# Fewer warm-up products, a strip in halves, D added by VectorE, and loads in another order

**Trace summary.** One profiled execution on the slowest core, in us unless ns is written; L12 is line 12 of the kernel. 1 busy time (PEld: TensorE's weight loads), 2 busy tenths in 40 slices (PEclk: granted clock), 3 DMA queues, 4 the chain that ended last, 5 costly groups with the idle time before them and its releaser, 6 DMA issues.

```text
span 208.5 us, 4394 instructions
## 1 busy us (share of the span) xinstructions
PE 190.8 (91%) x1063; PEld 166.4 (80%) x1063; DVE 168.1 (81%) x368; ACT 120.9 (58%) x354; POOL 90.3 (43%) x144
## 2 busy tenths in 40 slices
PE   0049999999999999899999999999999999999994
PEld 0037999999999899787888888888888888888883
DVE  3985598789799976877999978788888878888662
ACT  2798974343736446237767656657566565656530
POOL 4850000001356778085564645546455464545500
PEclk9999999999999999999999999999999999999999
DMA  5973999999999999983767666677776676765324
GB/s 141 400 310 105 377 410 409 409 413 406 412 411 407 409 407 422 339 262 105 257 238 247 217 207 228 214 201 224 213 222 204 216 229 201 218 200 186 103 101 151
DMA packets 21520, 56.46 MB, mean 271 GB/s; under 512 B 3266, under 2 KB 3970, under 8 KB 21250
## 3 DMA queue, kind: packets, MB, share of 16 engines
q1 hardware_dynamic: 18002, 47.55, 62.2%
q0 software_dynamic: 2560, 8.39, 13.3%
q10 hardware_dynamic: 944, 0.36, 0.7%
HBM read 45.64 MB, written 10.65 MB: 270 GB/s over the span
## 4 chain that ended last, share of the span: by engine, by line
PE 87%; DMA 6%; DVE 4%; POOL 1%; issue 1%; DVEq 0%
PE z_ps L932 26%; PE y_ps L971 20%; PE k_ps L971 20%; PE z_ps L959 7%; DMA strip<-k_pad 5%; PE y_ps L904 3%; PE y_ps L998 2%; PE y_ps L997 2%; PE k_ps L998 2%; PE k_ps L997 2%; PE k_ps L913 1%; DMA par<-params 1%; PE y_ps L1020 1%; PE k_ps L1020 1%; PE y_ps L981 1%
## 5 line engine op out<-in xcount | busy, mean ns | idle before, releaser
L932 PE MATMUL z_ps<-xp,strip 128*128 128x512 f32 (+3 forms) x384 | 63.4, 326 | 0.3 <-DMA strip<-k_pad 0.3
L932 PEld LDWEIGHTS z_ps<-xp,strip 128*128 128x128 f32 x384 | 59.3, 196 | 4.3 <-DMA strip<-k_pad 0.4
L417 POOL DMA_INDIRECT b_hl<-b_tab,b_idx x32 | 37.7, 1178 | 15.3 <-issue 8.5
L412 POOL CAST ag<-a_hl 128x128 fp32r x64 | 23.3, 367 | 41.0 <-PE z_ps L959 30.4
L971 PE MATMUL y_ps<-w_hi,xp 128*128 128x512 f32 x120 | 39.5, 390 | 0.0
L971 PE MATMUL k_ps<-w_hi,xp 128*128 128x512 f32 x120 | 39.5, 390 | 0.0
L550 ACT ACTIVATE ag<-a_hl 128x64 fp32r x128 | 25.6, 249 | 20.5 <-issue 20.3
L462 ACT ACTIVATE xp<-z_all 128x512 fp32r<-128x512 f32 x32 | 19.7, 627 | 19.7 <-PE z_ps L932 18.2
L741 DVE TENSOR_TENSOR xp<-z_all,xp 128x512 fp32r<-128x512 f32 x32 | 26.5, 827 | 5.3 <-ACT xp L462 5.2
L971 PEld LDWEIGHTS y_ps<-w_hi,xp 128*128 128x128 f32 x120 | 22.5, 188 | 4.3
L971 PEld LDWEIGHTS k_ps<-w_hi,xp 128*128 128x128 f32 x120 | 22.5, 188 | 4.2
(11 more groups left out here) (138 smaller groups left out, 239.4 us busy)
## 6 DMA issues: line engine op xcount, KB each, us to landing
strip<-k_pad SPq DMA_DIRECT2D x31, 512.0 KB, 7.9
z_all<-x_conv SPq DMA_DIRECT2D x16, 512.0 KB, 8.5
x_t<-x_tile SPq DMA_DIRECT2D x32, 256.0 KB, 2.8
out<-a_raw SPq DMA_DIRECT2D x31, 256.0 KB, 2.4
a_raw<-a_t SPq DMA_DIRECT2D x2, 512.0 KB, 8.3
x_t<-b_rows SPq DMA_DIRECT2D x2, 512.0 KB, 8.8
w_sb<-w_t SPq DMA_DIRECT2D x2, 512.0 KB, 10.0
b_tab<-b_hl SPq DMA_DIRECT2D x1, 1024.0 KB, 10.1
```

Source lines behind the costliest of these rows:

```text
L412: last = g.tensor_copy(ag[:, s, :, :, q, :].rearrange("p c e r -> p e c r"), src)
L417: g.indirect_dma_start(out=b_hl[:, t % BS, :].bitcast(F32), out_offset=None, in_=b_tab, in_offset=bass.IndirectOffsetOnAxis(ap=b_idx[:, t: ...
L932: last = nc.tensor.matmul(z_ps[:, h % ZS, m * P:L], strip[:, h % SS, m * P:(m + 1) * P, t], xp[:, h % XS, 0:LC - m, e, :], start=(n == 0), ...
```

**Starting point.**

| | us |
|---|---|
| median of 3 runs | 210.38 (210.12 to 210.66) |
| profiled execution, own time | 210.57 |
| its span | 208.5 |
| TensorE busy | 190.8 (91%) |
| VectorE busy | 168.1 (81%) |
| ScalarE busy | 120.9 (58%) |
| GpSimd busy | 90.3 (43%) |
| head products (L932) on the chain that ended last | 26% of the span by the page |
| strip transfers on that chain | 5% |
| DMA, mean | 271 GB/s |

**Computes.**

```python
# x: (128, 32, 512) f32; batch row b, head h, position l
K = 2 * einsum('hn,hnl->hl', Ct, exp(dtA * arange(512))).real       # 64 states for each head
y = causal_convolution(x, K) + x * D[:, None]                       # by FFT in the reference
x = x + where(arange(512) < length[b], y, 0)                        # length: 78 to 453
A, Bw = lora_A_w[ids], lora_B_w[ids]                                # 32 adapters of rank 16
x = x + (x @ base_weight.T + base_bias + (x @ A.T) @ Bw.T)          # width 512
```

**Modification.** The last pair of x for the convolution is loaded with strip 25 instead of 24, W's second half with strip 27 instead of 26. There are 12 warm-up products ahead of group 1 and none behind it. Strip 1 is loaded in two halves, as strip 0 was. For groups 2 and 3 TensorE makes no product with D; VectorE adds D to the first lag in PSUM (`k_first_lag`), and ScalarE waits for it. Tile 2's x is loaded ahead of the two stores of B's tables, and the bias last. ScalarE brings tile 0's h down ahead of rounding tile 2's x, and VectorE masks tile 0's h ahead of tile 2's remainder.

```diff
-X_AT = {7: 8, 10: 9, 13: 10, 15: 11, 18: 12, 20: 13, 22: 14, 24: 15}
+X_AT = {7: 8, 10: 9, 13: 10, 15: 11, 18: 12, 20: 13, 22: 14, 25: 15}
-A_AT, B_AT, W_AT = {9: 0, 12: 1}, {17: 0, 19: 1}, {24: 0, 26: 1}
+A_AT, B_AT, W_AT = {9: 0, 12: 1}, {17: 0, 19: 1}, {24: 0, 27: 1}
-WARM_0, WARM_1 = 15, 2
+WARM_0 = 12
...
-                if h == 0:
-                    load_strip(h, 0, 0, L // 2, strip_begun)
-                    load_strip(h, 0, L // 2, L, strip_landed[0])
+                if h < 2:
+                    load_strip(h, h, 0, L // 2, strip_begun[h])
+                    load_strip(h, h, L // 2, L, strip_landed[h])
...
             load_x_tile(1, 1)
+            load_x_tile(2, 2)
             store_table(0, b_hl[:, :, :].bitcast(F32), tab_hi_stored)
             store_table(1, b_lo, tab_lo_stored)
+            load_x_tile(3, 3)
             sp.dma_start(bias_sb[:, :], bias.to_broadcast((P, L))).then_inc(bias_in, 16)
-            load_x_tile(2, 2)
-            load_x_tile(3, 3)
...
+                if k in K_AFTER:
+                    act.wait_ge(d_added, 1 + list(K_AFTER).index(k))
...
+            h_down(0, 0)
             x1_hi(2, 2, True)
-            h_down(0, 0)
             h_rounded(0, 0, True)
...
+            def k_first_lag(k):
+
+                (h0, h1), s = GROUPS[k], k % KS
+                dve.wait_ge(k_done, k + 1)
+                lag_0 = k_ps[0:1, s, 0:(h1 - h0) * NC:NC]
+                V.tensor_tensor(lag_0, lag_0, d_sb[:, h0:h1], ALU.add).then_inc(d_added, 1)
...
                     if h == last + XS:
+                        k_first_lag(k)
                         k_low(k)
...
             x1_of(2, 2, 0)
+            h_masked(0, 0)
             x1_remainder(2, 2)
-            h_masked(0, 0)
+            h_remainder(0, 0)
             x1_of(3, 3, 0)
-            h_remainder(0, 0)
...
-                    nc.tensor.matmul(k_ps[0:NA, s, i * NC:(i + 1) * NC], gg[:, s, i, :], ee[:, s, i, :],
-                                     start=(i == 0), stop=False)
+                    last = nc.tensor.matmul(k_ps[0:NA, s, i * NC:(i + 1) * NC], gg[:, s, i, :], ee[:, s, i, :],
+                                            start=(i == 0), stop=(k in K_AFTER and i == h1 - h0 - 1))
+                if k in K_AFTER:
+                    last.then_inc(k_done, 1)
+                    return
                 nc.tensor.matmul(k_ps[0:NA, s, 0:(h1 - h0) * NC:NC], row0[:, :], d_sb[:, h0:h1],
                                  start=False, stop=True).then_inc(k_done, 1)
...
-                if h == 0:
-                    pe.wait_ge(strip_begun, 16)
+                if h < 2:
+                    pe.wait_ge(strip_begun[h], 16)
...
-                    if h == 0 and (m, t, e) == (LC // 2, 0, 0):
-                        pe.wait_ge(strip_landed[0], 16)
+                    if h < 2 and (m, t, e) == (LC // 2, 0, 0):
+                        pe.wait_ge(strip_landed[h], 16)
...
             keep_warm(WARM_0)
             group(1)
-            keep_warm(WARM_1)
```

More of the change, by code:

```diff
@@ L188, in build @@
         tab_hi_stored, tab_lo_stored = sem("tab_hi_stored"), sem("tab_lo_stored")
-        k_stored, pad_stored, strip_begun = sem("k_stored"), sem("pad_stored"), sem("strip_begun")
+        k_stored, pad_stored, strip_begun = sem("k_stored"), sem("pad_stored"), [sem(f"strip_begun{n}") for n in range(2)]
         pool_step, dve_step = sem("pool_step"), sem("dve_step")
@@ L196, in build @@
             sem(n) for n in ("scaled", "mags", "turn_ready", "angle_ready", "cs_ready", "phased"))
-        k_hi_put = sem("k_hi_put")
+        k_hi_put, d_added = sem("k_hi_put"), sem("d_added")
         reduced, sines_ready, factors, k_done, k_hi_done, k_lo_done = (
```

**Forecast.** Saturated DMA engines were to limit the convolution's 1.25 us lead to 0.7 us at strip 26, with TensorE the bound afterwards; 0.7 + 0.1 from the first tiles = 0.8 us, giving 209.6 us, range 208.9 to 210.2.

**After the run.** Run time stayed within half a per cent, down by 0.19%.

The changed kernel takes 209.94 us (median of 20 runs, 209.35 to 210.70) against 210.35 us for the kernel before (20 runs, 210.11 to 210.68). The ratio is 0.9981, with a 95% interval of 0.9972 to 0.9990: 0.4 us faster, half of the 0.8 us forecast, and within 0.3%, to which the forecast had given 0.32. On a second chip, as a control, the ratio was 0.9967 (0.9956 to 0.9979), 0.6 us.

The account below looks back on a forecast made before the run.

Parts of the forecast that it names:

- Head 0 starts 1.0 us sooner: Start of the convolution: head 0 starts near 20.5 us instead of 21.5, a gain of 1.0 us.
- twelve warm-up products at 0.37 us each would be done by 19.1: Ahead of group 1: twelve products end by about 19.1 us, leaving group 1 bound by VectorE's factors, done at 19.37.
- Strip 1 in halves feeds head 1 in time: Early convolution: loading strip 1 in halves has it there in time for head 1; no size given.
- The DMA engines are saturated; strip 26 still lands at 73.6; 0.7 us survives: Late convolution: at about 410 GB/s strip 26 lands no sooner; of TensorE's 1.25 us lead 0.7 us survives.
- In the first tiles a wait of about 0.1 us goes: First tiles after the convolution: h sooner and the x tile sooner remove a wait of about 0.1 us.
- B's tables land 0.6 us later, close to when they are needed: First tiles: B's tables land 0.6 us later behind tile 2's x, close to tile 0's product with B.
- D moved takes two products of 0.13 us from TensorE: Convolution, D moved to VectorE: TensorE loses two 0.13 us products, making its lead 1.25 us in all.
- the shift is kept to the end: After the first tiles: TensorE is the bound, so the shift of 0.7 + 0.1 = 0.8 us lasts to the end.
- The middle of the sum: Convolution: TensorE comes 1.25 us ahead, strip 26 lands at 73.6 us, and 0.7 us of that survives.

Follow-up runs that it names:

- the start changed alone: Kernel before with 12 warm-up products, none behind group 1, and strip 1 in two halves; 210.85 us against 210.84, ratio 1.0010.

**Why the prediction was right about the side and forecast twice the gain.**

The main cause of the measured 0.4 us (0.6 on the second chip) is the order of the first tiles. Put alone in the kernel before, it brought 210.50 to 210.03 us, ratio 0.9971, where the whole change gave 0.9967 on the same chip; with the old order put back, the changed kernel fell behind the kernel before (ratio 1.0025). In medians on that second chip, the first tiles took the span from 208.7 to 208.2 us and the rest of the change took it on to 207.9, while the part of the time outside the span grew from 1.78 to 2.03 us, which D on VectorE brings with it. So the rest moves TensorE ahead of transfers that do not come sooner, and gives back nearly all that it wins.

The parts don't add up: the start gave nothing in the kernel before (ratio 1.0010), yet with the seventeen warm-up products put back the changed kernel came to 0.9995 (interval 0.9975 to 1.0014), and with the old order of x's last pair and W to 0.9989 (0.9978 to 0.9999). Both intervals reach those of the changed kernel, so what these two parts are worth there is not settled. A lead is worth something only as far as the next stop.

- "Head 0 starts 1.0 us sooner." It did, by 0.8 to 0.95 us (20.56 us). But with the start changed alone in the kernel before the time was 210.85 against 210.84 us. That twelve warm-up products at 0.37 us each would be done by 19.1 was wrong without harm: 0.37 is the mean of a slow pace and a quick one, the twelve took 5.16 us, and group 1 began at 19.54; head 0 waited for strip 0 all the same.
- "Strip 1 in halves feeds head 1 in time." Right, and too short a look: the half more is an issue of 0.43 us more in the queue ahead of strip 2, which in the profiled execution landed at 24.97 us (about 24.3 before) and started head 2 at 25.01. With the start changed alone head 0 began 0.3 us later, at 20.85, and strip 2 was in time. At group 2's products 0.14 us of the lead was left.
- "The DMA engines are saturated; strip 26 still lands at 73.6; 0.7 us survives." This held nearly: strip 26 landed at 73.70, TensorE waited 0.12 us for it, and the last head was masked 0.59 us sooner. That the number came so near is in part luck, as the lead that met strip 26 was not the one forecast: most of the start's share had been lost at strip 2. The Trainium skill, in "Perfetto Trace Analysis", Roofline, puts the ceiling of one core's 16 DMA engines at about 435 GB/s; this trace has 406 to 413 GB/s in every slice of the page from 26 to 78 us, with the engines' share at 1.03, so the trace agrees that the convolution stands just under such a ceiling. A run shows that the bytes in this stretch matter: with one 512 KB pair of x loaded while the engines stood idle, the changed kernel went from 209.88 to 209.23 us.
- "In the first tiles a wait of about 0.1 us goes." This is the term that was mis-sized. It measured 0.4 us: 8.74 us from the last head's masking to tile 2's W products before, 8.33 after, and 8.32 with this part alone. The 0.11 us wait was read off, but not that the four products behind it took 0.71 instead of 0.47 us, nor that tile 2's x, landing near 89.0 us behind two tables of 1 MB, held tile 0's h until 93.39, 0.2 us before TensorE needed it. That was a second stop on any lead won earlier: with the start changed alone TensorE had to wait there until 94.02 us, and with the first tiles put back in the changed kernel the time was 0.9 to 1.2 us longer (ratio 1.0025), not 0.1.
- "B's tables land 0.6 us later, close to when they are needed." It showed: in one execution of the changed kernel B's rows landed at 93.39 us and tile 0's product with them began at 93.44, 0.3 us later than in the other, with most of the 0.3 lost before that.
- "D moved takes two products of 0.13 us from TensorE" and "the shift is kept to the end." The products went and the lead rose from 0.14 to 0.41 us, but the forecast itself had any lead above 0.7 us end at strip 26, so this part could win little. What it put at nothing is the cost: the part of the time outside the span rose from about 1.8 to 2.0 us. This is the step that failed. D alone in the kernel before took 211.20 against 210.75 us (ratio 1.0023), and the changed kernel with D back on TensorE took 209.71 against 210.75 (0.9954, 5 runs, the changed kernel not run beside it): 1.0 us under the kernel before, where 0.8 was forecast for the whole change.

The forecast gave 0.62 to a gain of over 0.3%; it measured 0.19% on the first chip, and 0.33% on the second. The middle of the sum nearly held, the tiles were worth four times their term, and D had a cost of 0.3 us or more that the sum lacked. The span did shrink by the 0.8 us forecast for the time, on the second chip, as the larger gain of the tiles made up for what the convolution kept less. On the first chip the median also kept less than the one execution traced (0.9 us sooner): the changed kernel's spans lie between 207.5 and 208.7 us over 20 runs. Two traces suggest why, and do not prove it: it now stands close to several stops (strip 2, strip 26, B's rows), and in the slower of the two strip 2 and B's rows came later.

**What to carry to other kernels.**

Where a transfer queue is full, time won ahead of it is no gain until bytes are taken out of that stretch: look for the stretch in which the DMA engines are idle (here 14.5 to 18 us) and move a load there. Before booking a lead, walk down the chain and list every landing that it will run into, the next stage's first tile included. And hold the trace's span against the kernel's own time over several runs, as a part that saves in the one can cost in the other.

**What the runs showed of the hardware.**

- The time outside the span isn't a constant of the chip: 1.72 to 1.86 us in all kernels with D added by TensorE, 1.95 to 2.09 us in all with D of two groups added by VectorE in PSUM. The cause is open.
- After TensorE had waited 1.20 and 0.36 us, with little work between, its granted clock fell from 1.00 to 0.50, the lower of its two levels (1.2 of 2.4 GHz), for about 3 us; a product of 512 columns then took 0.63 instead of 0.40 us. This was with the first tiles' old order put back in the changed kernel. The wait of 0.34 us at strip 2 in the changed kernel had no such effect. The Trainium skill, "TensorE: Matmul & The Clock Gate", What's actually happening, has these two levels only, and the trace agrees: the stretches of 1 us read 0.50, and 0.63 or 0.66 only where the fall or the rise lies inside.
- The warm-up products took 628 ns each at first and 397 ns later (they overlap, and start 0.43 and 0.23 us apart), and the moment of the change differed between executions: fifteen took 5.38, 5.56 and 6.12 us, twelve from 4.05 to 5.41. The granted clock read 1.00 throughout in the profile's rows, so here the pace has to be read off the products' own durations.
